# A two-layer vision tower on one core: long DRAM rows at the start, scores taken into SBUF between softmax steps, and another order for the last pass and the end

## Chip, core and metric

The kernel runs on one core of one Trainium2 chip. The number is the device time of one execution in microseconds (us). Before the change three executions gave 314.86, 315.71 and 316.18 us; the median is 315.71 us.

Engines, as the profile names them: PE is the matrix engine (PEld is its load of the stationary operand), DVE the vector engine, ACT the scalar engine, POOL the GpSimd engine, SP the engine that issues the transfers. Each runs its instructions in the order in which they are written and waits at semaphores.

## What is computed

64 images are cut into 16 patches each, 1024 tokens of 256 values. Two layers follow, each an attention with 16 heads of 64 over the 16 tokens of one image (causal; layer 1 adds distances) and then a block of its own. Cut to what matters:

```python
h = patches @ W.T + b + pos_emb                      # 768 features -> 256
h = h + attn0(layernorm(h))                          # softmax(q k / 8) v, out projection
h = h + ffn(layernorm(h))                            # relu, weights and hidden values rounded to 8-bit floats
h = h + attn1(layernorm(h))
h = h + int8_product(layernorm(h), rhs)              # rows and columns scaled by their largest value / 127, rounded
```

## The kernel before

Tokens are 8 tiles of 128, in two halves of 4 tiles. A *pass* is one attention over one half: passes 0 and 1 are layer 0, passes 2 and 3 layer 1. Values that need more than one rounding's precision are kept as a high and a low part (`HI`, `LO`), and the product is the sum of three matmuls.

A pass projects v in 8 pieces, q and k in 8 pairs of heads, and runs the attention in 4 *units* of two pairs. On DVE a unit is: take the four 32-row strips of scores out of PSUM (`L1123`, with the mask or the distances), for layer 0 add the mask (`L1131`), find the row maximum (`L1133`) and subtract it (`L1136`); ACT does exp (`L788`); DVE sums the rows, inverts and multiplies (`L1142` to `L1147`) and transposes four strips (`L1157`). The functions are `softmax_shift` and `softmax_finish`. PE then multiplies the result with v: `attend`.

The order is written by hand on each engine. On PE a pass is: v and q, k pieces with `scores(0)`, `scores(1)`; then v 4, `attend(0)`, `scores(2)`, v 5, q and k 6 and 7, v 6, `attend(1)`, `scores(3)`, v 7, the transposes for the next pass (`turn`), the out projection of pairs 0 to 3 (`out_hi`, `out_lo`, L553 to L562), `attend(2)`, two projections of the next pass, `attend(3)`, the out projection of pairs 4 to 7. `scores(u)` can only run once ACT has emptied the k of its pairs.

PSUM has a ring of four banks, `A`, emptied by ACT in the order of `uses_of_a`, and a ring of two double banks, `D`, for scores and out projections, emptied by DVE. A bank is given out again when its use four (or two) places earlier is emptied.

ACT empties an attend result twice, into `ot_full` and rounded into `ot_hi` (L801); POOL subtracts to get the low part (L385).

The end of the kernel: half 0 is quantised by DVE behind the softmax of pass 3 (`quantise_tokens`, L977 to L995), turned by PE behind `attend(3)` and multiplied by PE after the out projection. For half 1 DVE adds the out projection to h (L1183), makes statistics (`bn_stats`, then six small operations, L945 to L954), POOL raises to the power -0.5 (L348), and DVE and POOL quantise two tiles each. DVE scales the products (L1003), POOL adds h (L428), and DVE adds it for the last two tiles (L1246).

At the start SP issues 12 transfers of 128 KB for the first two tiles and the weights, 3 of 256 KB, two small ones, 2 of 768 KB (all with 1 KB in a row of DRAM), and then the q, k and v weights in pieces with 4 KB rows. The embedding runs on PE at L624 (slots 0, 1) and L635 (slots 2, 3), each instruction of the program as two records of the trace.

## Time and profile before

| | |
|---|---|
| median of three runs | 315.71 us |
| the profiled execution | 315.15 us |
| its span | 313.4 us |
| PE busy | 288.8 us (92%) |
| DVE busy | 229.0 us (73%) |
| ACT busy | 156.8 us (50%) |
| POOL busy | 90.3 us (29%) |
| mean clock granted to PE | 0.971 |

The span is the time between the first and the last instruction of the profiled execution; 1.75 us lie around it. The chain that ended last goes back from the last instruction to whatever released each one: of the span 58% lie on PE, 26% on DVE, 4% on ACT, 3% on transfers. In the timeline a row is one instruction, or a run of equal ones with its count behind x; the bracket is idle time before it and what ended it.

### The profile page before, as it was taken

What the parts mean: (1) busy time and instruction counts of PE and PEld (TensorE: products, weight loads), DVE (VectorE), ACT (ScalarE), POOL (GpSimd) and SP (SyncE); (2) the same over time, 40 slices, a digit from 0 to 9 for tenths busy, and PEclk for the clock granted to TensorE, in tenths of its full rate; (3) what the DMA queues carried; (4) which work ended last, traced back from release to release, by engine and by line L of the source; (5) the groups of instructions that cost most, each with busy time, mean ns of one, the idle gap of its engine ahead of it and who ended that gap; (6) DMA issues with size and microseconds to landing.
All of it is one profiled execution on the core that took longest, in us unless ns stands there. A gap on an engine that the chain in (4) does not pass through costs nothing.

```text
span 313.4 us, 7807 instructions
## 1 busy us (share of the span) xinstructions
PE 288.8 (92%) x3364; PEld 239.6 (76%) x3364; DVE 229.0 (73%) x456; ACT 156.8 (50%) x270; POOL 90.3 (29%) x99
## 2 busy tenths in 40 slices
PE   8999999998999999999998999999999999988522
PEld 7778778888888788979886777788988778777401
DVE  0069699998449978952687998697807669789495
ACT  1037784773724376563868334568462446724300
POOL 3010510324515020633340450034353103303463
PEclk9999999999999999999999999999999999997955
DMA  6999400000000000400930000000000000000003
GB/s 189 291 391 411 150 3 2 2 3 0 4 0 2 2 2 3 135 4 0 311 127 0 1 2 3 0 2 2 2 2 2 2 0 2 2 3 2 0 0 134
DMA packets 9265, 17.19 MB, mean 55 GB/s; under 512 B 1424, under 2 KB 6928, under 8 KB 8720
## 3 DMA queue, kind: packets, MB, share of 16 engines
q1 hardware_dynamic: 9232, 16.71, 15.2%
q8 instruction: 26, 0.43, 0.6%
q14 instruction: 7, 0.06, 0.1%
HBM read 15.66 MB, written 1.05 MB: 53 GB/s over the span
## 4 chain that ended last, share of the span: by engine, by line
PE 58%; DVE 26%; ACT 4%; DMA 3%; issue 3%; SPq 3%; POOL 1%; DVEq 0%; ACTq 0%
PE banks L475 38%; DVE pt L1157 6%; DVE work L1123 5%; PE banks L533 4%; PE dslot L515 4%; PE dslot L553 4%; PE dslot L554 3%; DMA work<-wqkv_dram 3%; PE dslot L562 3%; SPq L315 3%; DVE work L1147 2%; DVE wqkv L1013 2%; DVE rowsum L1142 1%; POOL xt L356 1%; DVE work L1131 1%
## 5 line engine op out<-in xcount | busy, mean ns | idle before, releaser
L475 PE MATMUL banks<-xt,wqkv 128*128 128x512 f32 x384 | 93.2, 396 | 0.7 <-POOL xt L356 0.6
L475 PEld LDWEIGHTS banks<-xt,wqkv 128*128 128x128 f32 x384 | 71.5, 188 | 18.5 <-POOL xt L356 0.9
L475 PE MATMUL banks<-wqkv,xt 128*128 128x512 f32 x192 | 51.5, 404 | 0.0
L1157 DVE STREAM_TRANSPOSE pt<-work 32x512 f32<-32x512 f32 x64 | 45.0, 703 | 1.2
L385 POOL TENSOR_TENSOR ot_lo<-ot_full,ot_hi 128x512 fp32r<-128x512 f32 x16 | 20.3, 1287 | 74.1 <-ACT ot_hi L801 74.1
L475 PEld LDWEIGHTS banks<-wqkv,xt 128*128 128x128 f32 x192 | 34.8, 188 | 8.1
L385 POOL TENSOR_TENSOR ot_lo<-early,ot_hi 128x512 fp32r<-128x512 f32 x16 | 20.2, 1286 | 65.8 <-ACT ot_hi L801 65.8
L554 PE MATMUL dslot<-wo_lo,ot_hi 128*128 128x256 f32 x128 | 31.9, 285 | 0.0
L784 ACT ACTIVATE work<-banks 128x512 f32<-128x512 f32 x24 | 14.2, 597 | 29.0 <-PE banks L475 26.5
L1183 DVE TENSOR_TENSOR h<-dslot,h 128x256 f32<-128x256 f32 x16 | 6.0, 415 | 29.7 <-PE dslot L562 29.7
L348 POOL TENSOR_TENSOR rstd<-veps,mhalf 128x4 f32<-128x4 f32 (+1 forms) x9 | 9.5, 1056 | 53.5 <-DVE veps L954 53.5
L554 PEld LDWEIGHTS dslot<-wo_lo,ot_hi 128*128 128x128 f32 x128 | 24.7, 193 | 0.1
L1123 DVE TENSOR_TENSOR work<-dslot,keep 32x512 f32<-32x512 f32 x32 | 22.0, 687 | 2.7 <-PE dslot L515 1.7
L1142 DVE TENSOR_REDUCE rowsum<-work 128x16 f32<-128x512 f32 x16 | 11.0, 685 | 17.0 <-ACT work L788 17.0
L475 PE MATMUL banks<-xt,w 128*128 128x512 f32 x96 | 23.2, 397 | 0.0
L1123 DVE TENSOR_TENSOR work<-dslot,alibi 32x512 f32<-32x512 f32 x32 | 22.0, 687 | 1.0
L801 ACT ACTIVATE ot_hi<-banks,bqkv 128x512 fp32r<-128x512 f32 x32 | 22.0, 689 | 0.0
L475 PEld LDWEIGHTS banks<-xt,w 128*128 128x128 f32 x96 | 17.7, 187 | 4.2
L356 POOL TENSOR_TENSOR xt<-xt_full,xt 128x256 fp32r<-128x256 f32 x20 | 15.5, 804 | 10.7 <-ACT xt L753 10.7
L770 ACT ACTIVATE work<-banks,bq 128x512 f32<-128x512 f32 x16 | 11.1, 693 | 14.8 <-PE banks L475 14.8
L533 PEld LDWEIGHTS banks<-pt,work 64*64 64x64 f32 x768 | 13.9, 138 | 5.7 <-issue 3.5
L788 ACT ACTIVATE work<-work 128x512 f32<-128x512 f32 x16 | 10.0, 626 | 15.3 <-DVE work L1136 15.3
(118 smaller groups left out, 511.1 us busy)
## 6 DMA issues: line engine op xcount, KB each, us to landing
work<-wqkv_dram SPq DMA_DIRECT2D x6, 512.0 KB, 10.3
early<-wqkv_dram SPq DMA_DIRECT2D x6, 512.0 KB, 5.7
ot<-w_dram SPq DMA_DIRECT2D x2, 1024.0 KB, 13.4
early<-patches_dram SPq DMA_DIRECT2D x2, 768.0 KB, 8.6
wo<-wo_dram SPq DMA_DIRECT2D x1, 1024.0 KB, 13.5
early<-wo_dram SPq DMA_DIRECT2D x1, 1024.0 KB, 9.2
out_dram<-ot SPq DMA_DIRECT2D x4, 256.0 KB, 2.2
early<-tok_w_dram SPq DMA_DIRECT2D x6, 128.0 KB, 2.8
```

The lines of the kernel that those rows point to most:

```text
L356: pool.tensor_tensor(xt[:, LO, :, cols], xt_full[:, :, cols], xt[:, HI, :, cols].bitcast(F32), ALU.subtract).then_inc(xt_lo, 1)
L385: pool.tensor_tensor(ot_lo[layer][:, pair, :], ot_full[layer][:, pair, :], ot_hi[:, pair, :].bitcast(F32), ALU.subtract).then_inc(o_lo, 1)
L475: mm = pe.matmul(out, lhsT(a, k), rhs(b, k), start=((k, a, b) == terms[0]), stop=((k, a, b) == terms[-1]))
L515: mm = pe.matmul(slot[rows, e, at:at + HP], qt[pair % 4][dims, cols], kt[pair % 4][dims, cols], start=True, stop=True)
L533: mm = pe.matmul(out[c][e * DH:(e + 1) * DH, at:at + HP], v[pair // 4 * HT + i][rows, head * DH:(head + 1) * DH], pt[rows, unit % 2, (e * ...
L553: pe.matmul(out, ot_hi[:, k, cols], wo_hi[layer][k], start=(k == 0), stop=False)
L554: pe.matmul(out, ot_hi[:, k, cols], wo_lo[layer][:, k, :], start=False, stop=False)
L784: act.activation(v[n], filled((p, "v", n))[:, :], ACT.Copy).then_inc(act_emptied, 1)
L801: ins = act.activation(dst[:, pair + j, :].rearrange("p (i c k) -> p i c k", c=2, k=HP), src, ACT.Identity, bias=bqkv[layer][:, 2 * PAIRS ...
L1123: ins = dve.tensor_tensor(dst, src, m, ALU.mult if layer == 0 else ALU.add)
L1142: step(dve.tensor_reduce(rowsum[:, :], s, AX.X, ALU.add))
L1157: last = dve.transpose(pt[rows, q % 2, :, near], S[rows, q % 2, :, :])
```

## The change

Seven parts.

1. Rows in DRAM: the first two tiles and the embedding weights lie in one tensor, `first`, and come in 4 transfers with rows of 2 KB and 4 KB; the six other tiles in 3 transfers with rows of 6 KB; the two biases in one.
2. The taking of the scores is a step of its own, `take`, and the takes of units 2 and 3 stand ahead of `softmax_finish` of the unit before.
3. The low part of the first output weights moves from DVE to POOL.
4. `statistics` uses `bn_aggr` (L1051) and one more operation.
5. Pass 3: ACT subtracts h of half 0 from its mean (`centre`), DVE finds the scales (`factors`), POOL rounds; PE turns the int8 weights and the four tiles of half 0 ahead of `attend(1)`, multiplies them behind v 7, and runs `attend(2)` ahead of the out projection of pairs 0 to 3. POOL finishes half 0 (`finish`).
6. Pass 3: h goes into the out projection's banks by a matmul with the identity (4 of them); the statistics of half 1 are taken from PSUM; pairs 6 and 7 are emptied once each by ACT, and DVE makes their low parts (`split_last`, L1111).
7. Half 1: DVE rounds all four tiles, two by two, PE turns and multiplies two by two, ACT, POOL and for the last two tiles DVE scale and add; the last two tiles leave in a transfer each.

```diff
--- before.py
+++ after.py
+FIRST = [slice(0, 1), slice(1, 2), slice(2, 4), slice(4, 6)]
...
-        order += [(p, "v", 5), *qk(p, 6, 7), (p, "v", 6), (p, "o", 2), (p, "o", 3), (p, "v", 7)]
+        order += [(p, "v", 5), *qk(p, 6, 7), (p, "v", 6)]
+        if p == PASSES - 1:
+            order += [("rhs", 0), ("rhs", 1), ("scale", 0), ("scale", 1)]
+            order += [("int8", 0, i) for i in range(HT)]
+        order += [(p, "o", 2), (p, "o", 3), (p, "v", 7)]
         if p < PASSES - 1:
             order += [("x", p, i) for i in range(HT)]
+        else:
+            order += [("product", 0, s) for s in range(D_OUT)]
...
+        order += [(p, "o", 6), (p, "o", 7)] if p < PASSES - 1 else [
+            (p, "o", 6), (p, "o", 6, "b"), (p, "o", 7), (p, "o", 7, "b")]
...
+    for s in range(D_OUT):
+        order += [("int8", 1, 2 * s), ("int8", 1, 2 * s + 1), ("product", 1, s)]
...
+            return [(f"first{c}", first[:, ks, :], t["first"][:, ks, :]) for c, ks in enumerate(FIRST)]
...
-            *first_chunks(), *second_chunks(),
-            ("tok_bias", tok_bias[:, :], t["tok_bias"]), ("pos", pos[:, :], t["pos"]), *tiles(2), *tiles(3),
+            *first_chunks(), *tiles(1),
+            ("biases", biases[:, :, :], t["biases"]), *tiles(2), *tiles(3),
...
+            def finish(i):
+
+                for e in range(2):
+                    if e == 0:
+                        pool.wait_ge(y_rows, i // 2 + 1)
+                    else:
+                        pool.wait_ge(act_emptied, A["product", i // HT, i % HT // 2] + 1)
+                    pool.tensor_tensor(y[:, i + e, :], y[:, i + e, :], rsb[:, :], ALU.mult).then_inc(y_columns, 1)
+                for e in range(2):
+                    pool.wait_ge(y_columns, i + e + 1)
+                    if i >= HT:
+                        pool.wait_ge(h_kept, i - HT + e + 1)
+                    pool.tensor_tensor(y[:, i + e, :], y[:, i + e, :], h[:, i + e, :], ALU.add).then_inc(y_ready, 1)
...
+                if p == 0:
+                    for part in range(2):
+                        pairs = slice(part * PAIRS // 2, (part + 1) * PAIRS // 2)
+                        pool.wait_ge(wo_hi_ready, part + 1)
+                        pool.tensor_tensor(wo_lo[0][:, pairs, :], raw_wo[0][:, pairs, :],
+                                           wo0_hi[part][:, :, :].bitcast(F32), ALU.subtract).then_inc(wo_lo_ready, 1)
...
+                if p == PASSES - 1:
+                    quantise_tokens()
                 split_o(2)
                 split_o(3)
                 if p < PASSES - 1:
                     split_all(p)
+                else:
+                    pool.wait_ge(act_emptied, A["scale", KD - 1] + 1)
+                    finish(0)
+                    finish(2)
...
+                    if pairs[0] == 0 and p == PASSES - 1:
+                        pe.wait_ge(h_biased, PASSES)
+                        pe.matmul(out, ident[:, :], h[:, HT + i, :], start=True, stop=False)
...
+                if p == PASSES - 1 and pairs[-1] == PAIRS - 1:
+                    pe.wait_ge(o_last, 4)
...
                 project_v(p, 6)
+                if p == PASSES - 1:
+                    turn_rhs()
+                    turn_quantised()
                 attend(p, 1)
                 scores(p, 3)
                 project_v(p, 7)
                 if p < PASSES - 1:
                     turn(p, normalised)
+                else:
+                    int8_product(0, 0)
+                    int8_product(0, 1)
+                    attend(p, 2)
                 for tiles in ((0, 1), (2, 3)):
                     out_hi(p, range(4), tiles)
                     out_lo(p, range(4), tiles)
-                attend(p, 2)
-                fill()
                 if p < PASSES - 1:
+                    attend(p, 2)
+                    fill()
                     attend(p, 3)
                     out_hi(p, (4, 5))
                     out_lo(p, (4, 5))
...
-                    fill_more()
...
+            for s in range(D_OUT):
+                pe.wait_ge(xq_ready, D_OUT + s + 1)
+                int8_transpose(1, 2 * s)
+                int8_transpose(1, 2 * s + 1)
+                int8_product(1, s)
...
+                act.activation(ot_hi[:, pair, :].rearrange("p (i c k) -> p i c k", c=2, k=HP), src, ACT.Identity,
+                               bias=bqkv[1][:, 2 * PAIRS + pair:2 * PAIRS + pair + 1]).then_inc(act_emptied, 2)
...
+            def centre(k, half, first, last):
+
+                act.wait_ge(mean_ready, k + 1)
+                for i in range(first, last):
+                    at = half * HT + i
+                    src = h[:, at, :] if half == 0 else out_bank(i)
+                    act.activation(xn[:, i, :], src, ACT.Identity, bias=moments[:, at, 0:1], scale=-1.0)\
+                        .then_inc(centred, 1)
...
+            def keep_h(s):
+
+                act.wait_ge(dve_full, D_AT[PASSES - 1, "out", s] + 1)
+                for i in (2 * s, 2 * s + 1):
+                    act.activation(h[:, HT + i, :], out_bank(i), ACT.Copy).then_inc(h_kept, 1)
...
+            def empty_product(half, s):
+
+                act.wait_ge(factor_ready, half + 1)
+                bank = filled(("product", half, s))
+                for e in range(2):
+                    i = half * HT + 2 * s + e
+                    ins = act.activation(y[:, i, :], bank[:, e * D:(e + 1) * D], ACT.Identity,
+                                         scale=tscale[:, i:i + 1])
...
+                    empty_rhs()
+                    empty_int8(0)
...
+                else:
+                    empty_product(0, 0)
+                    empty_product(0, 1)
+                    exp(p, 3)
+                    empty_o(p, 2)
+                    round_o(6)
+                    round_o(7)
...
+                for i in range(first, last):
+                    ins = dve.bn_aggr(moments[:, half * HT + i, :], stats[:, i, :])
+                    step(ins) if i < last - 1 else ins.then_inc(mean_ready, 1)
...
+                step(dve.tensor_reduce(amax[:, tiles], xn[:, tiles, :], AX.X, ALU.max, apply_absolute_value=True))
...
+                dve.scalar_tensor_tensor(out=factor[:, tiles], in0=trec[:, tiles], scalar=-INT8_MAX, in1=rstd[:, at],
...
+                    dve.scalar_tensor_tensor(out=lo[:, :, c, :], in0=src, scalar=bias, in1=hi[:, :, c, :].bitcast(F32),
...
+                take(0)
                 softmax_shift(0)
                 if p < PASSES - 1:
                     normalise(norm, 1 - half)
                 softmax_finish(0)
+                take(1)
                 softmax_shift(1)
-                if p == 0:
-                    split_wo0(0)
+                if p == PASSES - 1:
+                    factors(6, 0, 0, HT)
+                take(2)
                 softmax_finish(1)
                 softmax_shift(2)
-                if p == 0:
-                    split_wo0(1)
+                take(3)
                 softmax_finish(2)
                 softmax_shift(3)
                 softmax_finish(3)
                 if p == PASSES - 1:
-                    quantise_tokens(6, 0, 0, HT)
+                    split_last(6)
+                    split_last(7)
+                    for s in range(D_OUT):
+                        n = D_AT[p, "out", s]
+                        dve.wait_ge(dve_full, n + 1)
+                        for e in range(2):
+                            step(dve.bn_stats(stats[:, 2 * s + e, :], dslot[n % D_RING][:, e, 0:D]))
+                        statistics(half, 2 * s, 2 * s + 2)
+                    return
...
+            factors(7, 1, 0, 2)
+            quantise_tokens(2, 0, 2)
+            factors(8, 1, 2, HT)
+            quantise_tokens(3, 2, HT)
...
+        "first": np.concatenate([chunks(x["L0_tok_W"].T), patches[:, :, 0:2 * P]], axis=2),
+        "patches": patches[:, :, 2 * P:].reshape(P, KF, 3, 2 * P).transpose(0, 2, 1, 3),
+        "biases": np.stack([rows(x["L0_tok_b"]), np.tile(x["L0_tok_pos_emb"], (P // PATCHES, 1))], axis=1),
...
```

How the order stands on DVE in pass 1, from the take of unit 2 on, before the change (`work` holds the scores of a unit, `dslot` is a bank of the ring D, `pt` the transposed weights):

```order
L1123 TENSOR_TENSOR work<-dslot,keep 32x512 x4
L1131 TENSOR_TENSOR work<-work,masked 128x512
L1133 TENSOR_REDUCE rowmax<-work 128x16
L1136 TENSOR_TENSOR work<-work,rowmax 128x512
L1142 TENSOR_REDUCE rowsum<-work 128x16
L1144 RECIPROCAL rinv<-rowsum 128x16
L1147 TENSOR_TENSOR work<-work,rinv 128x512
L1157 STREAM_TRANSPOSE pt<-work 32x16x32 x4
L1123 TENSOR_TENSOR work<-dslot,keep 32x512 x4
```

The take of unit 3, the last row, follows the transposes of unit 2. In the changed kernel, beginning at the take of unit 1, it reads:

```order
L1222 TENSOR_TENSOR work<-dslot,keep 32x512 x4
L1234 TENSOR_TENSOR work<-work,masked 128x512
L1236 TENSOR_REDUCE rowmax<-work 128x16
L1239 TENSOR_TENSOR work<-work,rowmax 128x512
L1222 TENSOR_TENSOR work<-dslot,keep 32x512 x4
L1245 TENSOR_REDUCE rowsum<-work 128x16
L1247 RECIPROCAL rinv<-rowsum 128x16
L1250 TENSOR_TENSOR work<-work,rinv 128x512
L1260 STREAM_TRANSPOSE pt<-work 32x16x32 x4
```

The take (L1123, now L1222) stood behind the four transposes of the unit before; it now stands ahead of its row sum. The same holds for unit 3 and in every pass.

On PE in pass 3, before: the q and k projections of pairs 6 and 7 end in v 6 (here the first row), then `attend(1)` (L533), `scores(3)` (L515), v 7, the out projection of pairs 0 to 3 (two groups that end in L562), `attend(2)`, the int8 weights (L594, L597), pairs 4 and 5, `attend(3)`:

```order
L475 MATMUL banks<-wqkv,xt 128x512 x6
L533 MATMUL banks<-pt,work 64x64 x32
L515 MATMUL dslot<-early 64x64 x32
L475 MATMUL banks<-wqkv,xt 128x512 x6
...
L562 MATMUL dslot<-wo_hi,ot_lo_52 128x256 x8
...
L533 MATMUL banks<-pt,work 64x64 x8
...
L594 MATMUL banks<-identb,rhs 128x128 x4
L597 MATMUL banks<-rhs,ones 128x128 x2
...
L533 MATMUL banks<-pt,work 64x64 x8
```

In the changed kernel the int8 weights (L634, L637) and the tiles of half 0 (L494) stand ahead of `attend(1)` (L563), the products (L647) behind v 7, and `attend(2)` ahead of the out projection, whose first group ends in L602:

```order
L501 MATMUL banks<-wqkv,xt 128x512 x6
L634 MATMUL banks<-identb,rhs 128x128 x4
L637 MATMUL banks<-rhs,ones 128x128 x2
L494 MATMUL banks<-identb,w2q 128x128 x8
L563 MATMUL banks<-pt,work 64x64 x32
L541 MATMUL dslot<-early 64x64 x32
L501 MATMUL banks<-wqkv,xt 128x512 x6
L647 MATMUL banks<-rq,early 128x256 x8
L563 MATMUL banks<-pt,work 64x64 x8
...
L602 MATMUL dslot<-wo_hi,ot_lo_52 128x256 x8
...
L563 MATMUL banks<-pt,work 64x64 x8
```

What stood between `attend(2)` and `attend(3)` (L594, L597) and behind `attend(3)` now stands between v 6 and `attend(1)`, and the out projection of pairs 0 to 3 has moved behind `attend(2)`.

## Rows read from the trace of the kernel before

**Rows 1.** By stretch: length, busy of each engine, PEclk, DMA share, GB/s; the start.

```profile
5.00:6.00 1.00, 1.00 (x6) 0.90 (x5) 0.00 (x0) 0.00 (x0) 0.00 (x0) 1.00 0.89 256
...
18.00:19.00 1.00, 1.00 (x6) 0.88 (x5) 0.90 (x7) 0.00 (x0) 0.00 (x0) 1.00 1.04 420
```

**Rows 2.** Timeline (start us, length us, what, count, idle before) of PE at the start.

```profile
3.70 4.52 PE L624 MATMUL dslot<-early 128*128 128x256 f32 x16
...
9.77 6.28 PE L624 MATMUL dslot<-early 128*128 128x256 f32 x28 [0.18 <-DMA early<-patches_dram]
...
16.64 8.01 PE L635 MATMUL dslot<-early 128*128 128x256 f32 x36 [0.59 <-DMA early<-patches_dram]
...
24.49 1.04 PE L456 MATMUL banks<-ident,xn 128*128 128x128 f32 x8
```

**Rows 3.** Chain that ended last, in order of time: start us, length us, what.

```profile
10.21 10.08 DMA work<-wqkv_dram
...
22.88 1.05 DVE xn L963 x3
```

**Rows 4.** Timeline of DVE, pass 1, units 1 to 3 of the softmax.

```profile
112.56 0.69 DVE L1142 TENSOR_REDUCE rowsum<-work 128x16 f32<-128x512 f32 x1 [1.44 <-ACT work L788]
...
117.18 2.84 DVE L1123 TENSOR_TENSOR work<-dslot,keep 32x512 f32<-32x512 f32 x4
...
120.06 0.69 DVE L1131 TENSOR_TENSOR work<-work,masked 128x512 f32<-128x512 f32 x1
...
133.87 0.69 DVE L1142 TENSOR_REDUCE rowsum<-work 128x16 f32<-128x512 f32 x1 [0.70 <-ACT work L788]
```

**Rows 5.** Timeline of PE, scores and attends, passes 0, 1, 2.

```profile
67.23 1.11 PE L515 MATMUL dslot<-early 64*64 64x64 f32 x64
...
82.11 0.46 PE L533 MATMUL banks<-pt,work 64*64 64x64 f32 x16 [0.21 <-DVE pt L1157]
...
113.60 1.11 PE L515 MATMUL dslot<-work 64*64 64x64 f32 x64
...
124.21 1.11 PE L515 MATMUL dslot<-early 64*64 64x64 f32 x64
...
138.51 0.46 PE L533 MATMUL banks<-pt,work 64*64 64x64 f32 x16 [0.55 <-DVE pt L1157]
...
214.36 1.11 PE L515 MATMUL dslot<-early 64*64 64x64 f32 x64
...
228.03 0.46 PE L533 MATMUL banks<-pt,work 64*64 64x64 f32 x16
```

**Rows 6.** Timeline of PE and ACT, last pass.

```profile
259.55 1.11 PE L515 MATMUL dslot<-work 64*64 64x64 f32 x64
...
269.28 0.60 ACT L784 ACTIVATE early<-banks 128x512 f32<-128x512 f32 x1 [0.19 <-PE banks L475]
...
283.33 0.67 ACT L817 ACTIVATE rq<-banks 128x256 bf16<-128x256 bf16 x2
...
291.13 1.22 ACT L759 ACTIVATE early<-banks 128x256 bf16<-128x256 bf16 x4
...
283.51 0.71 PE L597 MATMUL banks<-rhs,ones 128*128 128x128 f32 x4 [2.27 <-ACT ot_hi L801]
```

**Rows 7.** Last pass by stretch; columns as in Rows 1.

```profile
272.90:279.70 6.80, 6.08 (x48) 5.82 (x48) 5.86 (x10) 1.23 (x2) 1.44 (x2) 1.00 0.02 4
...
285.00:286.00 1.00, 1.00 (x7) 1.00 (x6) 0.96 (x4) 0.00 (x0) 0.00 (x0) 0.50 0.00 0
```

**Rows 8.** Timeline of DVE and PE, the end.

```profile
293.58 0.76 DVE L1183 TENSOR_TENSOR h<-dslot,h 128x256 f32<-128x256 f32 x2 [3.54 <-PE dslot L562]
...
301.97 0.96 DVE L977 TENSOR_SCALAR xn<-h,mean,rstd 128x256 f32<-128x256 f32 x2
...
306.17 0.61 PE L468 MATMUL banks<-identb,w2q 128*128 128x128 bf16 x4 [2.11 <-DVE w2q L995]
...
307.67 1.73 DVE L1003 SCALAR_TENSOR_TENSOR work<-dslot,tscale,rsb 128x256 f32<-128x256 f32 x4 [0.78 <-PE dslot L608]
```

More of the change, by code:

```diff
@@ L100, in uses_of_a @@
             order += qk(p + 1, 1)
-        else:
-            order += [("int8", 0, i) for i in range(HT)]
-    order += [("int8", 1, i) for i in range(HT)]
+    for s in range(D_OUT):
+        order += [("int8", 1, 2 * s), ("int8", 1, 2 * s + 1), ("product", 1, s)]
     return {key: n for n, key in enumerate(order)}
@@ L114, in uses_of_d @@
             order += [("down", half, s) for half in range(HALVES) for s in range(D_OUT)]
-    order += [("product", half, s) for half in range(HALVES) for s in range(D_OUT)]
     return {key: n for n, key in enumerate(order)}
@@ L245, in build @@
         o_even = sem("o_even")
+        o_last = sem("o_last")
         o_lo = sem("o_lo")
@@ L422, in _ @@
             power(7, 1, 0, 2)
[L423 to L429 removed]
+            power(8, 1, 2, HT)
+            finish(HT)
         @block.tensor
@@ L523, in attend @@
                 pe.wait_ge(pt_ready, p * UNITS + unit + 1)
-                out = [a_use((p, "o", 2 * unit + c)) for c in range(2)]
+                apart = p == PASSES - 1 and unit == UNITS - 1
+                if not apart:
+                    out = [a_use((p, "o", 2 * unit + c)) for c in range(2)]
                 for j in range(2):
                     pair = 2 * unit + j
+                    if apart:
+                        out = [a_use((p, "o", pair)), a_use((p, "o", pair, "b"))]
                     for i in range(HT):
@@ L753, in empty_turn, with empty_int8 @@
                     act.activation(xt[:, HI, :, cols], src, ACT.Copy).then_inc(act_emptied, 1)
-            def empty_int8(half):
-                for i in range(HT):
+            def empty_int8(half, first=0, last=HT):
+                for i in range(first, last):
                     src = filled(("int8", half, i))[:, 0:D // 2].bitcast(BF16).rearrange("p (k n) -> p k n", k=KD)
@@ L1188, in attention @@
                     token_stats(half, 2 * s, 2 * s + 2)
[L1189 to L1196 removed]
+                statistics(half)
             def add_down(half):
```

297 lines of the change are left out of this document (145 added, 152 removed).

## The prediction

> **What bounds the kernel now.** I read the busy shares and the chain of waits first, then the waits of PE, then the timeline of each engine. PE is busy for nine tenths of the span, so the question for every edit is whether it moves a moment at which PE stands idle. There are three kinds.
>
> At the start PE's embedding runs at the pace of the transfers: 16 records take 4.52 us, while the next 28 take 6.28 (0.224 each) and 36 take 8.01 (0.2225 each), with waits of 0.18 and 0.59 for DMA between [rows 2]. The chain of waits instead goes through the first q, k, v weights, which land at 10.21 + 10.08 = 20.29; DVE's normalised tile is ready at 22.88 + 1.05 = 23.93 [rows 3]. PE turns it at 24.49, as its own work ends (16.64 + 8.01 = 24.65) [rows 2]. The two paths are nearly even, so shortening the transfers alone gives only PE's own slack.
>
> In the passes PE waits for DVE only at `attend(3)`: 0.21 us in pass 0 and 0.55 us in pass 1, none in pass 2 [rows 5]. DVE's idle time elsewhere in a unit (1.44 us before the row sum of unit 1) ends with ACT's exp [rows 4]; but those idle times cost nothing where PE is the one in arrears.
>
> At the end the chain goes PE, DVE, PE, DVE: the first output pair is ready for DVE at 293.5, the last int8 tiles at 306.17, and the last scaling of four tiles ends at 307.67 + 1.73 = 309.40, four us before the span's end at 313.4 [rows 8].
>
> **Part 1, the start.** The new transfers are 4 of `first` and one of 768 KB before anything else. If PE runs without a pause from 3.70, its 48 records for slots 0 and 1 end at 3.70 + 48 x 0.224 = 14.45, and 36 more at 22.46; the turn starts 0.16 earlier, at 22.3 instead of 24.49 [rows 2]: 2.2 us less. Slots 0 and 1 need 2.36 MB (1.57 MB and 0.79 MB) by 3.70 + 24 x 0.224 = 9.1. The old 1 KB rows flowed at 256 GB/s in the sixth us, 4 KB rows at 420 GB/s in the nineteenth [rows 1]. From 2 us on, 2.36 MB take 5.6 us at 420 and 9.2 us at 256: they are there at 7.6 or at 11.2. The first costs nothing, the second 2.1 us, so the gain lies between 0.1 and 2.2. The new rows are of 2 to 6 KB, nearer the 420, so I take 2.2. DVE is not late: even if all of the 23.93 - 16.05 = 7.9 us from the end of slot 1 (9.77 + 6.28) to the normalised tile stayed, it would be ready at 22.3. Every q, k, v piece comes earlier than before, as 4.72 MB at 420 land the first at about 13.
>
> The Trainium skill says in "DMA: Bandwidth & Descriptors", Specifications, that 512 bytes are enough for line rate. By that rule 1 KB rows were at full rate already and long rows bring nothing; the 256 against 420 above speak against it here. By it the sum below would be 2.1 us higher; it is the first rival.
>
> **Part 2, scores taken during exp.** This is where I expect the loss. `take(3)` now stands ahead of `softmax_finish(2)`, and needs `scores(3)`, which PE issues behind `attend(1)`. PE finishes `scores(3)` at 67.23 + 1.11 = 68.34 in pass 0, at 125.32 in pass 1 and at 215.47 in pass 2 [rows 5]. Queued behind that wait on DVE are the finish of unit 2, the shift and the finish of unit 3, and for them waits PE's `attend(3)`. The same happens one unit earlier: the take of unit 2 waits for scores that end at 113.60 + 1.11 = 114.71 in pass 1 [rows 5], where before DVE began its row sum at 112.56 [rows 4]. DVE then needs 2.88 (117.18 to 120.06) + 4.62 (112.56 to 117.18) + 2.17 (three operations, 0.69 each and 0.03 between) and is at 124.4, still ahead of `scores(3)` at 125.3, so `scores(3)` decides.
>
> From there DVE has a take of 2.88, a finish of 4.62, a shift of 2.17, 0.70 for ACT's exp and a last finish of 4.62 [rows 4]: 15.0 us, or 14.3 in layer 1, which adds no mask. The transposed weights come at 83.3, 140.3 and 229.8. `attend(3)` started at 82.11, 138.51 and 228.03 [rows 5]. The losses are 1.2, 1.8 and 1.7 us, 4.7 together, each at a place from which PE runs almost without a pause. Nothing in between gives them back: PE's waits for DVE at the out projection are shorter than these and lie ahead of `attend(3)`. The bounds are 3.7 (the mask operation, slowed in pass 1 beside POOL, back at its price, and a turn of ACT saved) and 5.7 (a transposition or two beside POOL).
>
> **Part 3, low weights on POOL.** It takes two operations off DVE in pass 0. They covered the exp; now the wait for scores stands there, and the count of 15.0 has no place for them. Worth nothing; POOL is idle then. **Part 4, `bn_aggr`.** Five operations against seven, all small. The trace has no such operation; between 0.1 and 0.45 us each (a small one of DVE, and a `bn_stats`) it is -0.3 to +0.6 on the two places of the end. I take 0.
>
> **Parts 5 and 6, pass 3.** Scores of unit 2 end at 259.55 + 1.11 = 260.66 [rows 6]. Take, finish and a shift without the mask (2.88 + 4.62 + 1.45) bring DVE to 269.65, exp to 270.35. ACT empties v 6 only behind that exp (269.28 before; 0.5 us to the next), then the two int8 weights and two scales (four small empties of about 0.3, as the 0.67 for two and the 1.22 for four, so 1.2) and two of four tiles (0.3 each) [rows 6] before the ring of four gives `attend(1)` its banks: 270.35 + 0.5 + 1.2 + 0.6 = 272.7, where before it ran right after v 6. `scores(3)` end at 274.9, take and finish give the weights for `attend(2)` at 282.4. PE's v 7 and the products end near 278, and the out projection of pairs 0 to 3, which used to fill this time, now stands behind. PE idles 4 us.
>
> Behind it come `attend(2)` 1.1, the out projection of pairs 0 to 3 with 6.1 [rows 7], four identity matmuls of two records, 1.8 by [rows 2], pairs 4 and 5 with 1.9, `attend(3)` 1.1, low parts 1.0, and 1.4 for the first two tiles of pairs 6 and 7: 14.4, so the first output pair at 296.8, against 293.5.
>
> The clock comes on top. After PE's idle 2.27 us [rows 6] it ran with 0.50, 1.2 GHz, in the stretch at 285, 7 records in 1 us against 48 in 6.1 at 1.00, 2.4 GHz [rows 7]. There are two idle stretches of that size or more now. At 0.50 over some 3 us each the scores come 1.1 later, with POOL's new work beside DVE 0.4, and the out projection 2.1. Output pair at 300.4. Bounds: 296.8 and 301.5.
>
> **Part 7, the tail.** From the first output pair: 1.4 until the second, 1.3 for its statistics, then twice 3.2 for factors and rounding (301.97 to 306.17 is 4.2 for the same with a normalisation of 0.96) = 9.1; 1.5 from there to DVE's scaling (306.17 to 307.67); 0.9 for two tiles instead of 1.7 for four; and the 4.0 behind, less 0.4 as the last transfer is half as large: 15.1. Before it was 313.4 - 293.5 = 19.9 [rows 8]. So the end comes at 300.4 + 15.1 = 315.5, 2.1 us later; with an undisturbed clock at 311.9, 1.5 us earlier.
>
> **The sum.** -2.2 + 4.7 + 0 + 0 + 2.1 = +4.6 on the profiled execution of 315.15: 319.7. The median of three runs is 0.56 above that execution, which I leave inside the range.
>
> **Rivals.** *The start gives nothing* (rows as fast as before): 0.1 instead of 2.2, 321.8. For it: the sixth us was also paced by SP's issues, and slot 1 now needs one whole transfer. Against it: [rows 1].
>
> *The clock stays at 2.4 GHz in pass 3*: 315.15 - 2.2 + 4.7 - 1.5 = 316.1, no change. For it: small work (int8 turns, products) lies in both gaps; against: the gap of 4 us has none.
>
> *Faster*: the clock stays, and `attend(1)` is not held by the ring, so that it starts behind PE's own 2.2 us of int8 work at 271.4 (1.3 less), and the rounding without POOL beside it takes 2.6 a time, not 3.2 (1.2 less): 313.6. It decides from the point where the first output pair is ready before 296. For it: 301.97 is a slow case of its operation (0.96). Against it: ACT's queue, counted above.
>
> **Chances.** Forecast 0.60 (own range 317.6 to 321.6), start without gain 0.12, clock undisturbed 0.16, faster 0.12. About 0.5% (1.6 us) is what a measurement of this kernel can tell from no change. Faster 0.12; same 0.15, nearly all of the third case; slower 0.73. The range leaves 0.1 on each side: 315.0 to 322.6.
>
> **What would show it.** PE's wait in front of `attend(3)` near 1.3 us in passes 0 to 2, ended by the transposes; DVE waiting for PE in front of the takes of units 2 and 3; the turn on PE at 22.3; in pass 3 a gap of about 4 us before `attend(2)`, a granted clock of 0.50 behind it; and 15 us from the first output pair to the end. I am wrong if those waits in the passes are missing, or if the tail is under 13 us.

## The result: 327.3 us, and where the 11.6 us went

The changed kernel takes 327.29 us (median of four executions, 325.67 to 328.99); the kernel before, beside it on the same chip, took 315.66. The ratio is 1.037, its 95% interval 1.031 to 1.043. The forecast was 319.7 with a range up to 322.6: slower was right, the size was not, +4.6 against +11.6.

The page of the changed kernel (first the span, then busy time, share of the span and instructions of each engine, and the clock granted to PE in 40 slices, in tenths):

```profile
span 324.7 us, 7828 instructions
...
PE 291.5 (90%) x3372; PEld 243.3 (75%) x3372; DVE 221.8 (68%) x434; ACT 160.8 (50%) x286; POOL 104.4 (32%) x109
...
PEclk9999997999999999999999999999999999996995
```

PE is busy for 2.7 us more and the span is 11.3 us longer, so PE stands idle for 8.6 us more. Its waits say where (what waited, for whom: us in total, times, longest):

```profile
PE banks L563 <- DVE pt L1260: 12.4, 4, 5.5
PE banks L494 <- DVE w2q L1100: 5.2, 2, 4.4
PE dslot L541 <- ACT early L821: 2.2, 1, 2.2
PE dslot L668 <- DMA early<-first_dram: 2.1, 1, 2.1
```

L563 is an `attend` that waits for its transposed weights: four times, 12.4 us. Before there were two such waits, 0.76 us together [rows 5]. To put each loss in its place I compare the starts of the same instructions in both traces. PE of the changed kernel, the start, `scores(1)` of pass 0, `attend(3)` of passes 0, 1 and 2, and `attend(2)` of pass 3:

```profile
3.70 2.32 PE L668 MATMUL dslot<-early 128*128 128x256 f32 x8
8.16 8.90 PE L668 MATMUL dslot<-early 128*128 128x256 f32 x40 [2.14 <-DMA early<-first_dram]
16.90 7.93 PE L678 MATMUL dslot<-early 128*128 128x256 f32 x36
24.67 1.04 PE L482 MATMUL banks<-ident,xn 128*128 128x128 f32 x8
...
47.58 1.16 PE L541 MATMUL dslot<-early 64*64 64x64 f32 x64 [2.23 <-ACT early L821]
...
87.13 0.46 PE L563 MATMUL banks<-pt,work 64*64 64x64 f32 x16 [2.31 <-DVE pt L1260]
...
145.93 0.46 PE L563 MATMUL banks<-pt,work 64*64 64x64 f32 x16 [2.32 <-DVE pt L1260]
...
237.67 0.46 PE L563 MATMUL banks<-pt,work 64*64 64x64 f32 x16 [2.30 <-DVE pt L1260]
...
292.05 0.90 PE L563 MATMUL banks<-pt,work 64*64 64x64 f32 x15 [5.47 <-DVE pt L1260]
```

In the table, "late by" is the start after less the start before, "of it new" is what a row adds to the row above it, and "forecast" is what the prediction has for that row; all in us.

| up to | before | after | late by | of it new | forecast |
|---|---|---|---|---|---|
| turn at the start | 24.49 | 24.67 | 0.2 | +0.2 | -2.2 |
| `scores(2)`, pass 0 | 56.62 | 59.80 | 3.2 | +3.0 | 0 |
| `attend(3)`, pass 0 | 82.11 | 87.13 | 5.0 | +1.8 | +1.2 |
| `attend(3)`, pass 1 | 138.51 | 145.93 | 7.4 | +2.4 | +1.8 |
| `attend(3)`, pass 2 | 228.03 | 237.67 | 9.6 | +2.2 | +1.7 |
| first output pair | 293.58 | 309.62 | 16.0 | +6.4 | +6.9 |
| end of the span | 313.4 | 324.7 | 11.3 | -4.7 | -4.8 |

The last two rows, pass 3 and the tail, came close to the forecast. The first five are 7.1 us above it: 2.4 at the start, 3.0 in the first units of pass 0, 1.7 in the waits at `attend(3)`.

### The profile page after: what moved, and what is told of

Its sections match the earlier page's. It is cut to its first block, busy times and chain, and to the rows that moved or that the text cites. A ratio compares the mean times of both kernels' runs of the same rounds, so it can differ in the third digit from the quotient of the medians.

```text
span 324.7 us, 7828 instructions
## 1 busy us (share of the span) xinstructions
PE 291.5 (90%) x3372; PEld 243.3 (75%) x3372; DVE 221.8 (68%) x434; ACT 160.8 (50%) x286; POOL 104.4 (32%) x109
## 3 DMA queue, kind: packets, MB, share of 16 engines
HBM read 15.66 MB, written 1.05 MB: 51 GB/s over the span
## 4 chain that ended last, share of the span: by engine, by line
PE 66%; DVE 22%; ACT 4%; issue 3%; DMA 2%; POOL 1%; SPq 0%; DVEq 0%; ACTq 0%
PE banks L501 39%; DVE pt L1260 6%; PE dslot L541 5%; DVE work L1222 5%; PE banks L563 5%; PE dslot L589 3%; PE dslot L602 3%; PE dslot L591 3%; PE dslot L668 3%; PE dslot L678 2%; DVE work L1250 2%; DMA early<-first_dram 2%; DVE rowsum L1245 2%; DVE work L1239 2%; POOL xt L356 1%
## 5 line engine op out<-in xcount | busy, mean ns | idle before, releaser
L501 PE MATMUL banks<-wqkv,xt 128*128 128x512 f32 x192 | 52.6, 411 | 0.0
L402 POOL TENSOR_TENSOR ot_lo<-early,ot_hi 128x512 fp32r<-128x512 f32 x16 | 20.9, 1326 | 66.6 <-ACT ot_hi L847 66.6
L402 POOL TENSOR_TENSOR ot_lo<-ot_full,ot_hi 128x512 fp32r<-128x512 f32 x14 | 18.1, 1313 | 61.3 <-ACT ot_hi L847 61.3
L1222 DVE TENSOR_TENSOR work<-dslot,alibi 32x512 f32<-32x512 f32 x32 | 22.0, 687 | 14.2 <-PE dslot L541 13.4
L348 POOL TENSOR_TENSOR rstd<-veps,mhalf 128x4 f32<-128x4 f32 (+1 forms) x9 | 10.3, 1147 | 63.2 <-DVE veps L1056 63.2
L1222 DVE TENSOR_TENSOR work<-dslot,keep 32x512 f32<-32x512 f32 x32 | 22.0, 687 | 11.4 <-PE dslot L541 10.6
L563 PE MATMUL banks<-pt,work 64*64 64x64 f32 x768 | 17.3, 226 | 12.7 <-DVE pt L1260 12.4
L563 PEld LDWEIGHTS banks<-pt,work 64*64 64x64 f32 x768 | 14.4, 138 | 17.5 <-issue 8.7
L1296 DVE TENSOR_TENSOR h<-dslot,h 128x256 f32<-128x256 f32 x12 | 4.5, 415 | 25.7 <-PE dslot L602 25.7
L847 ACT ACTIVATE ot_hi<-banks,bqkv 128x512 fp32r<-128x512 f32 x30 | 20.7, 690 | 0.0
L356 POOL TENSOR_TENSOR xt<-xt_full,xt 128x256 fp32r<-128x256 f32 x20 | 16.7, 866 | 11.0 <-ACT xt L799 11.0
```

Source lines behind the costliest of these rows:

```text
L348: pool.tensor_tensor(rstd[:, half * HT + first:half * HT + last], veps[:, tiles], mhalf[:, tiles], ALU.pow)\
L356: pool.tensor_tensor(xt[:, LO, :, cols], xt_full[:, :, cols], xt[:, HI, :, cols].bitcast(F32), ALU.subtract).then_inc(xt_lo, 1)
L402: pool.tensor_tensor(ot_lo[layer][:, pair, :], ot_full[layer][:, pair, :], ot_hi[:, pair, :].bitcast(F32), ALU.subtract).then_inc(o_lo, 1)
L501: mm = pe.matmul(out, lhsT(a, k), rhs(b, k), start=((k, a, b) == terms[0]), stop=((k, a, b) == terms[-1]))
L563: mm = pe.matmul(out[c][e * DH:(e + 1) * DH, at:at + HP], v[pair // 4 * HT + i][rows, head * DH:(head + 1) * DH], pt[rows, unit % 2, (e * ...
L847: ins = act.activation(dst[:, pair + j, :].rearrange("p (i c k) -> p i c k", c=2, k=HP), src, ACT.Identity, bias=bqkv[layer][:, 2 * PAIRS ...
```

## Experiments

Eleven kernels were run. "After" in an edit means the changed kernel, "before" the first one; every time is compared with the kernel before of its own group of runs (medians 314.95 to 315.66). Where I subtract the medians of two kernels of different groups, the difference is uncertain by that 0.7 us as well.

### The early takes, in both kernels

```diff
-                take(2)
                 softmax_finish(1)
+                take(2)
                 softmax_shift(2)
-                take(3)
                 softmax_finish(2)
+                take(3)
                 softmax_shift(3)
```

The changed kernel with this edit, everything else kept. 

> The changed kernel with the takes of units 2 and 3 back behind the transposes of the unit before; all else as changed. Theory (the early take makes DVE wait for scores that PE has not issued): the waits of PE in front of attend(3), 1.8 us in pass 0 and 2.3 in passes 1 and 2 beyond what they were, go, 6.4 us; and in pass 3 the weights for attend(2) no longer wait for scores(3), so PE's gap of 5.5 us there goes with the slow clock behind it, 6 to 8 us more. 327.3 - 6.4 - 7 = about 314. Rival (the takes are harmless and the new end and POOL's work are what is slow): 325 to 327, with the gap before attend(2) still there.

Measured: 309.25 us, ratio 0.981 (0.978 to 0.985). The four waits at L563 are gone, and in pass 3 `attend(2)` starts at 276.66 with no wait. What is left of them in this kernel:

```profile
PE banks L563 <- DVE pt L1260: 0.7, 2, 0.5
```

The early takes cost the changed kernel 18.0 us; the rest of the change is a gain. That is 4.6 us more than the 13.4 of the expectation. In the two profiled executions `scores(2)` of pass 0 comes 2.1 us earlier, ahead of any late `attend`; that part belongs to the start and to the clock behind `scores(1)` in these two executions, and not to the takes. `attend(3)` of pass 2 comes 9.0 us earlier and `attend(3)` of pass 3 18.1, so pass 3 alone gives 9.1 and not 7.

The reverse, the kernel before with only `take` split off and moved early. 

> The kernel before with only the takes of units 2 and 3 moved ahead of softmax_finish of the unit before; the two low weight subtractions stay on DVE ahead of them. Theory: 1.2 us in pass 0, 1.8 to 2.3 in passes 1 and 2, 4.7 to 6.4 in all, and in pass 3 about 2 us as the weights for attend(3) come 2.2 us later while attend(2) is not held: 315.7 + 6 to 8 = 322 to 324. Rival (the exp gap is really filled and pays): 313 to 316.

Measured: 325.15 us, ratio 1.032 (1.027 to 1.036), so 10.0 us from the order of two steps on DVE, a little above the 322 to 324 that were expected. At `attend(3)` PE waits 2.33, 2.33 and 2.31 us, as in the changed kernel. But here the lag grows by 1.5 us more between `attend(3)` of pass 1 (142.66) and the first scores of pass 2 (189.08): 46.42 us, against 44.89 before and 44.80 after. The clock tells why. This kernel from the wait in pass 1 on, by stretch (length, busy and instructions of PE, PEld, DVE, ACT, POOL, then the granted clock, DMA share, GB/s):

```profile
142.00:145.00 3.00, 2.34 (x69) 2.23 (x70) 0.60 (x1) 0.92 (x2) 0.07 (x1) 0.75 0.03 5
145.00:148.00 3.00, 3.00 (x20) 3.00 (x20) 0.00 (x0) 1.51 (x3) 2.53 (x2) 0.68 0.00 0
148.00:150.00 2.00, 2.00 (x11) 1.68 (x11) 0.00 (x0) 0.22 (x1) 0.00 (x0) 1.00 0.00 0
```

and the changed kernel behind the same wait of 2.32 us:

```profile
146.00:149.00 3.00, 3.00 (x81) 2.93 (x82) 0.00 (x0) 1.78 (x4) 0.43 (x1) 1.00 0.02 5
149.00:152.00 3.00, 3.00 (x19) 2.62 (x18) 0.00 (x0) 1.11 (x3) 2.10 (x2) 1.00 0.00 0
```

After the same idle time PE runs at 2.4 GHz in one execution and partly at 1.2 GHz in the other, which costs 1.5 us each time. Such a stretch follows two of the three waits of 2.3 us in this profile, none of those at `attend(3)` of passes 0 to 2 in the changed kernel's, and all three in that of `a_split_dve` below (0.50, 0.54 and 0.54 in the three us behind them), which is that kernel's slowest execution, 327.47 us at a mean clock of 0.959. So the clock is a likely cause of the wider scatter of the changed kernel, 3.3 us where before had 1.3: its slowest execution, 328.99 us, had a mean clock of 0.959, the profiled one 0.970. The order is not strict, as its fastest one, 325.67, had 0.967. What decides whether the clock falls behind such a wait stays open.

### Which of the two takes it is

The kernel before with `take(2)` alone early, and with `take(3)` alone early.

> The kernel before with take(2) alone issued early on DVE, take(3) where it was. Theory A (an early take holds DVE's queue until scores have ended): in pass 1 take(2) can start only at the end of scores(2), about 114.7 us, where the row sum of unit 1 began at 112.56, so exp(2) and the finish of unit 2 come up to 1.9 us later and PE meets a wait of 1 to 2.3 us at attend(3); that is 1 to 2 us in each of passes 0 to 2 and a spell of the half clock (1.4 us) after some of these waits: 318 to 321 us. Theory B (only take(3), which waits for the last scores of the pass, costs): no wait in front of attend(3) beyond the 0.2 to 0.55 us of before, 313 to 316 us.

> The kernel before with take(3) alone issued early on DVE, take(2) where it was. Theory A: take(3) waits for the end of scores(3), 125.3 us in pass 1, and what stands behind it on DVE starts then; attend(3) waits about 1.7 us more than before in each of passes 0 to 2, with a spell of the half clock after some of them: 319 to 323 us, and this run and the one of take(2) alone do not add up to the 325.15 us of both, since the later wait covers the earlier. Theory B (take(2) is the costly one and take(3) only follows it): 313 to 316 us.

Measured: `take(2)` alone 320.43 (ratio 1.017, 1.015 to 1.020), `take(3)` alone 326.0 (1.035, 1.032 to 1.038; one of its four runs, 331.42, had a mean clock of 0.942, and the median of the other three is 325.49). The later take costs as much as both, as Theory A had it, though above its 323. For `take(2)` Theory A has the time and misses the place. PE in pass 1 of the kernel with `take(2)` early:

```profile
134.84 0.36 PE L553 MATMUL dslot<-wo_hi_a,ot_hi 128*128 128x256 f32 x1 [1.02 <-DVE work L1122]
...
142.21 0.46 PE L533 MATMUL banks<-pt,work 64*64 64x64 f32 x16 [0.20 <-DVE pt L1160]
```

The wait is not at `attend(3)` but ahead of it, at the out projection, for a bank of the ring D: DVE is late with unit 2, and its late `take(3)` also frees the bank late (5.1 us of such waits in four passes, against 1.5 in two before). With `take(3)` early that bank is freed in time, and the wait stands at `attend(3)`. DVE and PE of that kernel, pass 1:

```profile
126.64 2.84 DVE L1122 TENSOR_TENSOR work<-dslot,keep 32x512 f32<-32x512 f32 x4 [3.20 <-PE dslot L515]
```

```profile
141.99 0.46 PE L533 MATMUL banks<-pt,work 64*64 64x64 f32 x16 [2.94 <-DVE pt L1160]
```

DVE stands idle 3.20 us for `scores(3)`, until 126.64, while the finish of unit 2 behind it in its queue could have run from 124.39 on, when ACT had ended its exp.

### The low weights on POOL

```diff
+                if p == 0:
+                    split_wo0(0)
...
+                if p == 0:
+                    split_wo0(1)
```

(on DVE in `attention`, and the two subtractions dropped on POOL.) First the changed kernel with that alone; then with this and the old place of the takes.

> The changed kernel with the low part of the first output weights made by DVE again, ahead of the takes of units 2 and 3 in pass 0. Theory (POOL's two subtractions beside DVE's first softmax slow the subtraction of the row maximum from 0.69 to 2.05 us, exp comes late, ACT's k of pair 3 behind it, scores(1) too, and PE's clock falls): scores(1) back from 47.6 to 46.1, the clock stays at 1.00, scores(2) from 59.8 to 56.8: 3.0 us less, 324.3. Rival (chance of the profiled execution, or something else in the first 60 us): less than 1 us, 326.5 to 327.5.

> The changed kernel with the takes of units 2 and 3 in their old place and the low part of the first output weights on DVE. With the takes old it took 309.25. Theory (POOL's work beside the first softmax costs 0.5 to 1 us of attend(3) in pass 0 once DVE is late for nothing else, since PE makes up part of the 1.6 us at scores(1)): 308.3 to 308.8. Rival (with no wait behind it, POOL's two subtractions are free or gain, as DVE is relieved of 2.3 us): 309.2 to 311.

Measured: 324.79 (1.029, 1.025 to 1.033), so the step to POOL costs the changed kernel 2.5 us by the medians; and 307.73 (0.976, 0.974 to 0.979), 1.5 less than with the old takes alone and below both expectations. In both cases the intervals overlap, with four runs each; the ten runs further down are the surer ones. With the split on DVE the wait at `scores(1)` is as short as before the change (first that kernel, then the kernel before), and `scores(2)` starts at 56.52, as against 59.80:

```profile
45.86 1.16 PE L535 MATMUL dslot<-early 64*64 64x64 f32 x64 [0.78 <-ACT early L815]
45.95 1.16 PE L515 MATMUL dslot<-early 64*64 64x64 f32 x64 [0.78 <-ACT early L775]
```

The trace of the changed kernel shows what POOL does. POOL and DVE in pass 0:

```profile
40.53 2.41 POOL L417 TENSOR_TENSOR wo_lo<-wo,wo_hi_a 128x1024 fp32r<-128x1024 f32 x1
42.89 2.85 POOL L417 TENSOR_TENSOR wo_lo<-wo,wo_hi_b 128x1024 fp32r<-128x1024 f32 x1
```

```profile
43.52 0.69 DVE L1236 TENSOR_REDUCE rowmax<-work 128x16 f32<-128x512 f32 x1
44.24 2.05 DVE L1239 TENSOR_TENSOR work<-work,rowmax 128x512 f32<-128x512 f32 x1
```

The subtraction that takes 0.69 us elsewhere takes 2.05, until 46.29, and POOL's own ended at 42.89 + 2.85 = 45.74. The reduction ahead of it, which reads one tensor, kept its 0.69 beside the same POOL instruction. ACT's exp waits for the subtraction, then the k of the next pair on ACT, then PE: 2.23 us at 47.58, against 0.8 before. Then the clock falls, to 0.50 in the stretch from 50 to 52; before it was 1.00 there.

The Trainium skill, "SBUF — State Buffer", section "SBUF: two separate sides", says that GpSimd and a VectorE instruction with two SBUF inputs share a pair of ports as an exclusive lock: the one that starts first holds it for its whole instruction and the other is blocked. The trace agrees in kind: the two-input subtraction ends 0.55 us after POOL's, the one-input reduction is not touched.

Is it the POOL step itself, or only where DVE stands in the changed kernel? The kernel before, with the split on POOL and nothing else:

> The kernel before with the split of the out projection's weights (wo) on POOL instead of DVE, nothing else. Theory A (POOL's subtraction over 128x1024 slows DVE's subtraction beside it from 0.69 to about 2.05 us, and scores(1) of pass 0 starts up to 1.6 us late): partly made up by the DVE time it relieves, 315.5 to 317 us. Theory B (DVE is relieved and POOL is idle there): 313 to 315 us. With the kernel after the same split cost 2.5 us by the runs, so if this run shows nothing the cost lies in where DVE stands in that kernel, not in POOL itself.

Measured: 317.71 us, ratio 1.007 (1.004 to 1.009) in ten runs. It costs here too, 2.6 us by the medians and 2.1 by the ratio. DVE and, below it, PE of this kernel:

```profile
44.02 0.69 DVE L1139 TENSOR_REDUCE rowmax<-work 128x16 f32<-128x512 f32 x1
44.74 2.04 DVE L1142 TENSOR_TENSOR work<-work,rowmax 128x512 f32<-128x512 f32 x1
```

```profile
48.07 1.80 PE L521 MATMUL dslot<-early 64*64 64x64 f32 x64 [2.32 <-ACT early L781]
49.80 2.55 PE L481 MATMUL banks<-wqkv,xt 128*128 128x512 f32 x6
```

The scores behind the wait take 1.80 us instead of 1.16: the clock again (0.59 in the stretch from 48 to 50). The ten executions bear it out: four took 315.5 to 316.85 us at a mean clock of 0.969 to 0.971, six 317.56 to 318.26 at 0.965 or 0.966. That Theory A stopped at 317 is the clock's share, which it had left out.

### The start

Part 1 alone, in the kernel before; and two kernels with the old takes and the split on DVE, that is `a_both` of above, each with one more edit. The first cuts `first` into six transfers:

```diff
-FIRST = [slice(0, 1), slice(1, 2), slice(2, 4), slice(4, 6)]
+FIRST = [slice(k, k + 1) for k in range(6)]
```

the second has a hold in SP's queue instead:

```diff
+                if name == "patches1":
+                    sp.wait_ge(loaded["first2"], 16)
```

> The kernel before with only part 1: the long DRAM rows and the fewer, larger transfers at the start. Theory (the third transfer, 512 KB, lands at 8.2 us since the transfers queued behind it take their share of the 16 engines, and PE waits 2.1 us for it): the turn on PE starts at 24.6 as before, 315.7 +- 0.5. Rival (the start gains on its own and something else took it in the changed kernel): 313.5.

> As a_both, with the transfer of the first two tiles and the weights cut in six equal parts of 256 KB instead of two of 256 and two of 512 KB. Theory (a transfer lands late because those issued behind it share the engines): SP needs 0.9 us more before the 768 KB, each part needs only itself: PE's wait for first falls from 1.2 to 2.1 us to 0.5 or less, 1 us less than a_both, 307.5. Rival (the landing is set by the bytes that have flowed, 1.05 MB for the third part however it is cut): no difference to a_both.

> As a_both, with SP holding back the 768 KB of tiles 2 and 3, and all behind it, until the third of the first four transfers has landed. Theory (sharing): that transfer lands at 5 to 6 us instead of 8.2, PE's wait for it is under 0.5 us, but tiles 2 and 3, issued near 6 and needed by 9, may then wait; 307 to 309. Rival (the landing is set by the bytes ahead of it): PE waits as long as in a_both and then again for tiles 2 and 3, 310 or more.

Measured: long rows alone 315.09 (0.999, 0.997 to 1.001, ten runs), no change; six transfers 306.78 (0.974, 0.971 to 0.977), 0.95 us under 307.73 with overlapping intervals; the hold 308.36 (0.978, 0.975 to 0.982), no gain. Why the start gives nothing shows in the changed kernel's DMA, by stretch (last two columns: DMA share, GB/s):

```profile
1.00:2.00 1.00, 1.00 (x5) 1.00 (x6) 0.00 (x0) 1.00 (x1) 0.69 (x5) 1.00 0.19 31
2.00:3.00 1.00, 1.00 (x6) 1.00 (x6) 0.00 (x0) 0.00 (x0) 1.00 (x2) 1.00 0.78 254
3.00:4.00 1.00, 1.00 (x6) 1.00 (x5) 0.00 (x0) 0.00 (x0) 0.77 (x1) 1.00 1.10 358
4.00:5.00 1.00, 1.00 (x5) 0.78 (x5) 0.00 (x0) 0.00 (x0) 0.00 (x0) 1.00 0.87 324
5.00:6.00 1.00, 1.00 (x5) 0.57 (x3) 0.00 (x0) 0.00 (x0) 0.00 (x0) 1.00 1.00 299
6.00:7.00 1.00, 0.02 (x1) 0.00 (x0) 0.00 (x0) 0.00 (x0) 0.00 (x0) 1.00 0.92 297
7.00:8.00 1.00, 0.00 (x0) 0.00 (x0) 0.00 (x0) 0.00 (x0) 0.00 (x0) 1.00 0.97 379
```

By 8.0 us these seven rows add up to 1.94 MB. The first three transfers are 1.05 MB, and yet the third is there only at 8.16, when PE's wait for it ends: transfers queued behind it moved bytes at the same time. The rate, 297 to 379 GB/s from 3 us on, lay between the two that I had. With six transfers of 256 KB PE does not wait at all:

```profile
3.80 12.09 PE L662 MATMUL dslot<-early 128*128 128x256 f32 x48
15.73 7.93 PE L672 MATMUL dslot<-early 128*128 128x256 f32 x36
23.50 1.04 PE L476 MATMUL banks<-ident,xn 128*128 128x128 f32 x8
```

The turn comes at 23.50, 1.0 earlier than before. It is not 2.2 earlier, since the 48 records take 12.09 us by themselves. The hold takes the wait away from the third transfer (24 records in a row from 3.88) and gives back 0.58 us at the next, with the turn at 23.73 (0.9 earlier than in `a_both`, but not in its median). What stays open: in the profile of the long rows alone, with the four transfers of the changed kernel, PE does not wait either (48 records from 3.77, turn at 23.31). The third transfer's landing thus moves by a us or more between kernels or executions with the same transfers; I have not found on what it depends.

### The order of pass 3

The changed kernel with the out projection of pairs 0 to 3 ahead of `attend(2)` in pass 3, as before:

```diff
                     int8_product(0, 1)
-                    attend(p, 2)
...
                 else:
+                    attend(p, 2)
                     out_hi(p, (4, 5))
```

> The changed kernel with the early takes left in and only the out projection of pairs 0 to 3 in pass 3 put back ahead of attend(2). Theory (PE's gap of 5.5 us there comes from the early take of unit 3 together with the new order; the out projection of 7.9 us with its four identity matmuls fills it): the gap and the slow clock behind it go, 5 to 7 us less, 320 to 322. Rival (attend(3) or the rounding behind it takes over the gap): 325 to 327.

Measured: 325.08 (1.031, 1.027 to 1.034), 2.2 under the changed kernel, with intervals that overlap; it is the rival's time, and not the 320 to 322 of the theory. The out projection fills the 5.47 us, and a new wait follows it. PE, pass 3:

```profile
296.73 0.46 PE L563 MATMUL banks<-pt,work 64*64 64x64 f32 x16
...
300.49 0.51 PE L589 MATMUL dslot<-wo_hi,ot_hi 128*128 128x256 f32 x1 [2.60 <-ACT ot_hi L847]
```

From the first scores of the pass `attend(3)` comes 52.5 us later, against 56.7: 4.2 us are won there, and the new 2.6 us are a part of what is left. The profiled execution begins that pass 2.8 us later than the changed kernel's (251.62 against 248.83), with the granted clock at 0.50 behind the wait in pass 1 and 0.57 behind that in pass 2, where the other kept 1.00. So the order in pass 3 is only the second best cure: with the takes in their old place there is nothing to fill.

### The best version

`a_six` (long rows in six transfers, old takes, split on DVE, the new end) takes 306.78 us, 2.6% less than the kernel before. The kernel `a_both` also shows that the new end is a gain when DVE is on time. From `attend(3)` of pass 3 to the end of the span it is 19.1 us in `a_both` (286.97 to 306.1) and in the changed kernel alike (305.56 to 324.7), against 26.5 before (286.93 to 313.4). Counted from the first scores of pass 3, so with the work that was put ahead of `attend(3)`, it is 66.7 (239.38 to 306.1) against 74.2 before (239.19 to 313.4).

## Why the forecast was too low

**The start (forecast -2.2, measured +0.2).** Two steps failed. The first is "the first costs nothing, ... so I take 2.2". I divided all bytes by a rate and took them to land in the order in which they were issued. The trace has a third transfer that lands when nearly twice its place in bytes has moved. The rival "the start gives nothing" came near this case ("slot 1 now needs one whole transfer") and had a chance of 0.12; the wait came in slot 0.

The second is "its 48 records for slots 0 and 1 end at 3.70 + 48 x 0.224". Where PE does not wait, the 48 records take 12.09 us (`a_six`) and 11.93 (long rows alone), not 10.75, as the first ones after 3.7 us come at a slower pace. PE of `a_six` by stretch, the number of records in brackets:

```profile
4.00:5.00 1.00, 1.00 (x3) 0.82 (x4) 0.00 (x0) 0.00 (x0) 0.00 (x0) 1.00 0.84 277
7.00:8.00 1.00, 1.00 (x7) 0.87 (x6) 0.00 (x0) 0.00 (x0) 0.00 (x0) 1.00 0.92 356
```

I had put all of the 4.52 us for 16 records down to the transfers. Why the first records are slow stays open; the granted clock reads 1.00 in these rows. So even without a wait the start gives 1.0 to 1.2 us.

The 256 GB/s of the sixth us [rows 1] was not the price of 1 KB rows either. In the kernel before, about 2.5 of the 4.2 MB that come in such rows have moved by 12 us, and the next ones go faster:

```profile
13.00:14.00 1.00, 1.00 (x7) 0.87 (x6) 0.00 (x0) 0.00 (x0) 0.10 (x1) 1.00 1.07 380
```

In the sixth us the transfers were of 128 KB, and SP issued one every 0.47 us or so, which makes about 275 GB/s. So the pace of the issues, which the rival named, can account for the 256; no run separates it from the length of the rows.

**The low weights on POOL (forecast 0, measured +3.0 in the profile, 2.5 by the medians).** The step that failed is "Worth nothing; POOL is idle then". I looked at what POOL did there and not at what DVE does beside a working POOL, although I had counted such a slowing elsewhere (0.4 us in pass 3, and the mask operation of pass 1). It is a DVE instruction on the chain DVE, ACT, PE: +1.36 on one instruction, +1.45 in PE's wait, and another 1.5 through the clock in the profiled execution.

**The waits at `attend(3)` (forecast 4.7, measured 6.4).** The mechanism was right: `scores(3)` decides, DVE's take starts as they end (129.21 + 1.11 = 130.32, and 130.39 in pass 1). From there to `attend(3)` I had 15.0 us, 14.3 in layer 1; measured are 15.6, 15.6 and 14.9. The mis-sized term is DVE's finish of unit 2, by about the same 0.6 each time. DVE and POOL of the changed kernel, pass 1:

```profile
130.39 2.84 DVE L1222 TENSOR_TENSOR work<-dslot,keep 32x512 f32<-32x512 f32 x4 [0.98 <-PE dslot L541]
...
134.28 1.26 DVE L1250 TENSOR_TENSOR work<-work,rinv 128x512 f32<-128x512 f32 x1
```

```profile
134.26 3.27 POOL L356 TENSOR_TENSOR xt<-xt_full,xt 128x256 fp32r<-128x256 f32 x4
```

The multiplication with the inverse, 0.69 elsewhere, takes 1.26 beside POOL (1.26 in pass 0 and 1.25 in pass 2). Before, it was the mask operation that met this POOL work, with 1.05; now the multiplication and POOL start together. What the sum lacked besides is the clock: I priced it in pass 3 alone, and the runs have it behind waits of 2.3 us in any pass, 1.5 us each, in some executions.

**Pass 3 (forecast +6.9 and -4.8, measured +6.4 and -4.7).** The mechanism and the sums came out, but two clock terms are wrong and cancel. Less the 9.6 us by which the pass starts late, `attend(1)` is at 272.4 (forecast 272.7) and the first output pair at 300.0 (300.4). Between them `attend(2)` is at 282.4. The forecast counted to 282.4 too, but then added 1.1 for a slow clock at the scores and 0.4 for POOL, which makes 283.9. The 0.4 came; the 1.1 did not, as PE waited only 1.09 and 0.28 us ahead of `attend(1)` and the granted clock stayed at 1.00 from 280 to 286. From `attend(2)` to the output pair I had 14.4 + 2.1 = 16.5, and measured are 17.6, as the slow clock lasted twice as long as my 3 us. That the pair came within 0.5 us of the forecast is in this part luck. PE idled 5.47 us and not 4, mostly as its own work ended 1 us earlier. The clock, by stretch, and DVE's first statistics from PSUM:

```profile
286.00:292.00 6.00, 0.58 (x6) 0.28 (x3) 5.76 (x10) 1.81 (x5) 6.00 (x8) 0.94 0.12 41
292.00:298.00 6.00, 5.95 (x77) 5.48 (x78) 5.14 (x8) 3.05 (x5) 3.28 (x4) 0.50 0.16 50
298.00:300.00 2.00, 2.00 (x18) 2.00 (x17) 0.88 (x2) 0.00 (x0) 0.38 (x1) 0.98 0.00 0
```

```profile
309.62 0.76 DVE L1286 BATCH_NORM_STATS2 stats<-dslot 128x6 f32<-128x256 f32 x2 [0.83 <-PE dslot L602]
310.42 0.25 DVE L1051 BATCH_NORM_AGGREGATE moments<-stats 128x2 f32<-128x6 f32 x2
```

1.2 GHz for six us behind the gap; [rows 7] let one expect the fall, but not its length. From 309.62 to the end are 15.1 us, as forecast, again with terms that offset each other: the rounding ends 8.7 us behind the first pair (forecast 9.1), DVE's scaling starts 2.4 behind it (1.5), and the last piece takes 3.1 (3.6). `bn_aggr` is 0.13 us a tile, within its bounds. What I did not draw from my own count is that the gap belongs to the takes: it is the count of `take(3)` behind `scores(3)`. By the medians `a_both`, that is the new end with the long rows, which give nothing by themselves, is worth -7.2 us, POOL's share with the old takes 1.5 and the early takes 18.0. These are steps from one kernel to the next, so that they add up is no proof of its own: 12.3 against 11.6 measured, and the 0.7 between them is the difference between the groups of runs.

**The range** ended at 322.6. It held the bounds of each cost by itself; but 0.1 for the start, 5.7 for the takes and 301.5 for the output pair together already give 324. The price that had no bound at all was the one taken at zero.

## What to carry to other kernels

Do not put a step that waits for another engine ahead of ready work in an in-order queue: here that turned idle time that cost nothing into a wait of the engine that bounds the kernel, and both takes together cost no more than the later one. Look also at what the step sets free, as the late `take(3)` of the first of the two single kernels held up a bank. Before moving work to an idle engine, list the two-input instructions of the busy one that it will run beside, and ask which of them is on the chain. When several parts are changed at once, try the ones that you price at zero alone: here one order of two calls hid a gain of 2%.

## What the runs showed of the hardware

- A DVE subtraction of 128x512 with two SBUF inputs took 2.05 us beside a POOL subtraction of 128x1024 (2.04 in another kernel) and 0.69 alone; a reduction with one input kept 0.69.
- Transfers queued behind one another shared the bandwidth: the third transfer, 1.05 MB into the queue, was there at 8.16 us, when over 1.9 MB had moved.
- Rows of 1 KB moved at 256 GB/s in the sixth us and at 380 in the fourteenth, rows of 4 KB at 420 in the nineteenth.
- The first records of PE's embedding came at 3 to 4 in a us, the later ones at 6 to 7, with a granted clock of 1.00 in both rows and no wait (`a_six`).
- After an idle time of PE of 2.3 us the granted clock was 0.50 to 0.75 in the stretches of about 3 us behind it in some executions and passes and 1.00 in others; after three waits of 2.9, 2.9 and 2.2 us in the kernel with `take(3)` alone it stayed at 1.00; after 5.47 us it was 0.50 for six.
